# Mixture-of-experts stage of a transformer layer: from one-hot gathers over eight experts to 39 sorted token blocks

## The chip, the cores and the metric

The kernel is one program that runs on all 8 cores of one Trainium2 chip (two dies, cores 0 to 3 and 4 to 7). Each core works alone on its share of the data: there is no exchange between cores. The metric is device time in microseconds (us) of the slowest core, the median over runs. In this text PE is the matrix engine, DVE the vector engine, ACT the scalar engine, POOL the GpSimd engine with the queue of software-made DMAs, and SP the engine whose queue carries most other DMAs.

## The reference

One layer: `x = x + attention(layernorm(x))`, then `x = x + experts(layernorm(x))`. The input is 4 sequences of 4096 tokens with 1024 features; 16 heads of 64, rotary embedding, causal mask. The expert part, cut to what matters:

```python
scores = x @ router_w                       # 8 experts
probs = softmax(scores)
w, idx = top_k(probs, 2); w = w / sum(w)
one_hot = jax.nn.one_hot(idx, 8)
gate = einsum('bted,edf->btef', dispatched, gate_proj)   # 1024 -> 2816
up   = einsum('bted,edf->btef', dispatched, up_proj)     # 1024 -> 2816
acts = silu(gate) * up
expert_out = einsum('btef,efd->bted', acts, down_proj)   # 2816 -> 1024
y = einsum('bted,bte->btd', expert_out, expert_w)
```

A token takes part in two experts only. Core `2b+p` owns the 2048 tokens of sequence `b` that lie in the 128-row tiles `2i+p`, which makes 4096 pairs of a token and an expert per core. The weights of the experts are f32 in DRAM, 277 MB in all, and every core reads all of them.

## The kernel before, in words

Instructions are written out by hand, in one list for each engine (`Builder.emit`, keys T for PE, V for DVE, S for ACT, G for POOL, Y for SP). Each list runs in its order; between lists there are semaphores. `Builder.barrier` (line 68) makes every engine wait for all that has been issued. So what stands ahead of an instruction in its own list, a DMA issue that waits included, holds it up.

**Stage A** (from line 190): keys and values of all 4096 tokens, in 8 chunks of 512 (loop `c`, line 249). `ph1_load_stats` (line 219) loads four tiles of x for the next chunk on SP, sums them on DVE (line 231) and squares them on ACT (line 235); `ln_stats_newton` (line 153) is a chain of 23 tiny DVE operations. Then come the normalisation (line 267), PE transposes (line 279), the K matmuls (line 303, evacuated by ACT at line 308, behind the squares in ACT's list), the V matmuls (line 323), and the rotation of the keys (lines 342 to 354). The weights `wk_sb` and `wv_sb` come in by casting DMAs on POOL.

**Stage B** (from line 363): queries of the own 2048 tokens, in 8 pairs of tiles (loop `pr`, line 415). `wq_sb` is loaded by a casting DMA on POOL (line 380), the tiles `xq` by SP (line 400); the q matmuls are line 459. The queries go to DRAM (`qT_s`).

**Stage C** (from line 498): attention in 4 query groups `j` of 512 tokens by 16 heads, with 8j+8 key tiles for each head, taken in pairs. Scores are line 588, exp is line 597, mask line 605, times V line 620. After the heads of a group come four tiles each of output projection (line 679), residual, layernorm, store of the normalised tokens to `hTok_s` (line 710) and of the residual sum to `x2_s` (line 714), and then for each tile a router: PE transposes, `hTt` (line 738), a matmul with 8 columns (line 746) and a chain of twelve tiny DVE operations and one exp on ACT (lines 753 to 786) that picks two experts.

**Stage D** (from line 797): the experts, one after the other. The rank of each token among those of an expert comes from small matmuls with a triangular matrix (line 836). For each expert `build_gT` (line 909) writes a one-hot matrix `gT` of 2048 tokens by 768 slots, PE transposes it into `gS` (line 938), and matmuls with it gather the tokens (lines 966, 970) into `hgT`. 768 is the fixed room per expert (`CAP`). Then there are six chunks of the hidden size: gate (line 1002) and up (line 1016) matmuls with the weights standing and 768 slots moving, tanh (lines 1025, 1028), two products (lines 1032 to 1047), and the down matmuls (line 1064), added up in `dwacc` on DVE (line 1077). Last, matmuls with `gS` spread the result back to the tokens (line 1121) and DVE adds it into `acc` with the router weight (line 1138). Weights come in by casting DMAs (f32 in DRAM, bf16 in SBUF) that POOL issues two chunks ahead (`load_chunk`, line 859, and `load_dchunk`, line 879). With the last expert the residual is read back (line 1108) and the output is written (line 1152).

Of the kernel before, what the change touches and what calls it, by code (L numbers as in the profile page):

```python
# [8 lines left out]
F32 = mybir.dt.float32  # L9
BF16 = mybir.dt.bfloat16  # L10
AF = mybir.ActivationFunctionType
# [4 lines left out]
D = 1024  # L16
# [7 lines left out]
FCH = [(0, 4), (4, 4), (8, 4), (12, 4), (16, 4), (20, 2)]  # L24
CAP = 768
CT = 6
# [3 lines left out]
        "dXR", "dX2W", "dX2X", "dHW", "dWgt", "dMA", "dMB", "dMD", "dME", "dHR", "dX2R", "dX2S", "dOut", "dOu2")  # L30


class Builder:
# [34 lines left out]
    def barrier(self):  # L68
        snap = [(n, self.cnt[n]) for n in SEMS if self.cnt[n] > 0]
        for eng in "TVSGY":  # L70
            self.wait_only(eng, [(n, v) for n, v in snap if n != eng])
# [14 lines left out]
def build_program():  # L86
# [13 lines left out]
    gate6_d = nc.dram_tensor("gate6", [8, 5, 128, DT, 512], F32, kind="ExternalInput")  # L100
    gate4_d = nc.dram_tensor("gate4", [8, 128, DT, 256], F32, kind="ExternalInput")
    up6_d = nc.dram_tensor("up6", [8, 5, 128, DT, 512], F32, kind="ExternalInput")
    up4_d = nc.dram_tensor("up4", [8, 128, DT, 256], F32, kind="ExternalInput")
    down6_d = nc.dram_tensor("down6", [8, 5, 128, 4, D], F32, kind="ExternalInput")
    down4_d = nc.dram_tensor("down4", [8, 128, 2, D], F32, kind="ExternalInput")
    iota_d = nc.dram_tensor("iota768", [128, 768], F32, kind="ExternalInput")
# [10 lines left out]
    out_d = nc.dram_tensor("out", [2048, D], F32, kind="ExternalOutput")  # L117
# [3 lines left out]
    x2_s = nc.dram_tensor("x2s", [2048, D], F32, kind="Internal")  # L121

    st = ExitStack()
    with st:
# [7 lines left out]
        w_sb = E(nc.sbuf_tensor("w_sb", [128, OT, 8], F32))  # L132
        msel = E(nc.sbuf_tensor("msel", [128, OT, 8], BF16))
# [19 lines left out]
        def ln_stats_newton(ncols, co=0, extra=()):  # L153
# [34 lines left out]
            return b.c("V")  # L188

        with ExitStack() as sA:  # L190
# [58 lines left out]
            for c in range(NCH):  # L249
# [108 lines left out]
                ln1T_free = b.tt()  # L358

        b.barrier()  # L360

        with ExitStack() as sB:
# [52 lines left out]
            for pr in range(8):  # L415
# [76 lines left out]
                qTq_free = ("dQW", b.c("dQW"))  # L492

# [3 lines left out]
        with ExitStack() as sC:  # L497
# [15 lines left out]
            pr_sb = EC(nc.sbuf_tensor("pr_sb", [128, 8], F32))  # L513
            p2_sb = EC(nc.sbuf_tensor("p2_sb", [128, 8], F32))
            mk1 = EC(nc.sbuf_tensor("mk1", [128, 8], F32))
            mk2 = EC(nc.sbuf_tensor("mk2", [128, 8], F32))
            rr1 = EC(nc.sbuf_tensor("rr1", [128, 1], F32))
# [279 lines left out]
        with ExitStack() as sD:  # L797
# [32 lines left out]
            for i in range(OT):  # L830
                bank = pA[i % 2]
                wl = [("V", router_done), ("dC", dC4)]
                if i >= 2:
                    wl.append(rk_done[i - 2])
# [480 lines left out]
```

How the kernel before makes its waits and increments, by code:

```python
        def run(e, ws=tuple(ws), fn=fn, inc=inc, k=k):  # L57
            for s, v in ws:
                e.wait_ge(sems[s], v)
            ins = fn(e)
            if inc is not None and ins is not None:
                ins.then_inc(sems[inc], k)
```

## Time and profile before

| what | value |
|---|---|
| runs of the kernel | 5145.86, 5146.35 and 5313.22 us, median 5146.35 us |
| profiled execution, slowest core: span from first to last instruction | 5154.7 us |
| spans of the 8 cores in it | 5126.6 to 5154.7 us |
| PE, DVE, ACT, POOL busy in it | 3945.0, 2201.2, 1069.0, 88.0 us |

The profile is of one execution on the slowest of the cores, and its span is the only own time that it carries; it lies 8.35 us above the median of the runs. Times within it count from the first instruction. PE matmuls are pipelined, so a row of several matmuls ends later than the next one starts: their pace is read from the starts. "PEclk" is the clock that PE was granted, as a share of 2.4 GHz; half of it is the lower level, 1.2 GHz. A DMA's "us to landing" is the median from its issue until all of it has arrived.

### The profile page before, as it was taken

The page shows a single profiled execution, that of the slowest core. Times are in us where ns is not written, and L with a number is a line of the kernel's source. Part 1 is how long each engine was busy: PE and PEld are TensorE (multiplying, and loading weights), DVE is VectorE, ACT ScalarE, POOL GpSimd, SP SyncE. Part 2 cuts the span into 40 slices and gives each one's busy share as a digit, 9 for nine tenths or more (in the row PEclk, how much of TensorE's full clock was granted, in tenths as well). Part 3 has the DMA queues.
Part 4 walks back from the last instruction along what each step waited for, and adds up shares of the span by engine and source line. Part 5 has one row for each costly group of instructions (what it writes and reads, how often), then busy time and mean ns, then how long its engine had stood idle before and what let it go on. Part 6 is the DMA issues. An engine that isn't in the chain of part 4 may idle for free.

```text
span 5154.7 us, 50793 instructions; the slowest of 8 cores (5126.6 to 5154.7 us)
## 1 busy us (share of the span) xinstructions
PE 3945.0 (77%) x17416; PEld 1684.6 (33%) x17416; DVE 2201.2 (43%) x3872; ACT 1069.0 (21%) x1457; POOL 88.0 (2%) x156
## 2 busy tenths in 40 slices
PE   4666354548759876999639989898998989989896
PEld 1322231111111111111125445444544545444453
DVE  4565564543432233211334535355353544535355
ACT  1111112324424433455301011010100101011010
POOL 0000000000000000000000000000000000000000
PEclk8777665665655565555569989898998989989898
DMA  4110311010010001000042514243250422414143
GB/s 93 41 41 25 86 41 41 0 49 0 15 35 0 0 17 33 0 0 0 25 110 50 86 19 81 36 74 62 38 98 1 86 50 54 82 25 86 25 82 127
DMA packets 73194, 234.26 MB, mean 45 GB/s; under 512 B 6128, under 2 KB 34800, under 8 KB 56688
## 3 DMA queue, kind: packets, MB, share of 16 engines
q0 software_dynamic: 35936, 147.09, 16.5%
q1 hardware_dynamic: 37008, 83.94, 5.4%
q8 instruction: 145, 2.38, 0.2%
q14 instruction: 105, 0.86, 0.1%
HBM read 352.92 MB, written 25.17 MB: 73 GB/s over the span
## 4 chain that ended last, share of the span: by engine, by line
PE 66%; DVE 21%; issue 5%; DMA 5%; ACT 2%; DVEq 1%; SPq 0%; another core or an unknown queue 0%; ACTq 0%
PE aops L620 11%; PE sps L588 10%; PE pA L1064 9%; PE pA L1002 5%; PE pA L966 4%; PE pA L1016 4%; DVE rcs L632 4%; PE pA L1121 3%; PE pB L1002 3%; PE kqv L303 2%; PE pB L1121 2%; PE kqv L323 2%; PE pB L1016 2%; PE psT L938 2%; PE pB L970 2%
## 5 line engine op out<-in xcount | busy, mean ns | idle before, releaser
L597 ACT ACTIVATE p_sb<-sps 128x1024 bf16<-128x1024 f32 x640 | 644.8, 1023 | 622.8 <-PE sps L588 622.7
L620 PE MATMUL aops<-p_sb,v_sb 128*65 128x512 bf16 x1280 | 641.0, 623 | 7.5 <-DVE p_sb L605 7.5
L588 PE MATMUL sps<-qTc,kT_sb 64*128 64x512 bf16 x1280 | 610.1, 590 | 33.1 <-DMA qTc<-qTs 31.4
L605 DVE TENSOR_TENSOR p_sb<-p_sb,masks_sb 128x1024 bf16<-128x1024 bf16 x256 | 177.1, 692 | 859.2 <-ACT p_sb L597 859.2
L1064 PE MATMUL pA<-dbuf,act_sb 128*128 128x512 bf16 x2112 | 474.2, 380 | 90.5 <-DVE act_sb L1047 80.1
L1077 DVE TENSOR_TENSOR dwacc<-pA,dwacc 128x512 bf16<-128x512 f32 x480 | 332.0, 692 | 125.3 <-PE pA L1064 63.0
L1016 PE MATMUL pA<-hgT,ubuf 128*128 128x512 bf16 x1408 | 343.3, 388 | 36.6 <-DVE act_sb L1047 36.6
L1025 ACT ACTIVATE t_sb<-pA 128x512 bf16<-128x512 f32 x176 | 105.1, 597 | 1255.7 <-PE pB L1002 1201.5
L966 PE MATMUL pA<-gT,hTok 128*128 128x512 bf16 x1024 | 346.3, 389 | 10.9 <-DMA hTok<-hToks 6.8
L1002 PE MATMUL pA<-hgT,gbuf 128*128 128x512 bf16 x1408 | 332.6, 379 | 11.2 <-ACT hgT L978 11.2
L1032 DVE SCALAR_TENSOR_TENSOR gp_sb<-t_sb,pA 128x512 bf16<-128x512 bf16 x176 | 121.0, 687 | 497.5 <-ACT t_sb L1028 467.9
L1064 PEld LDWEIGHTS pA<-dbuf,act_sb 128*128 128x128 bf16 x2112 | 199.8, 98 | 354.7 <-issue 132.3
L620 PEld LDWEIGHTS aops<-p_sb,v_sb 128*65 128x65 bf16 x1280 | 140.1, 150 | 499.1 <-issue 499.0
L588 PEld LDWEIGHTS sps<-qTc,kT_sb 64*128 64x128 bf16 x1280 | 92.6, 108 | 481.1 <-issue 473.5
L632 DVE RECIPROCAL rcs<-aops 1x512 bf16<-1x512 f32 x64 | 214.5, 3352 | 62.4 <-PE aops L620 62.0
L975 ACT ACTIVATE hgT<-pA 128x512 bf16<-128x512 f32 x64 | 38.2, 597 | 931.7 <-PE pB L970 863.9
L914 DVE TENSOR_SCALAR gT<-iota_sb,rank_sb 128x768 bf16<-128x768 f32 x128 | 79.3, 620 | 323.0 <-PE pg L970 310.0
L970 PE MATMUL pB<-gT,hTok 128*128 128x256 bf16 x768 | 215.1, 280 | 0.0
L635 PE MATMUL bcps<-rcs,sel_sb 128*128 128x512 bf16 x64 | 36.3, 567 | 214.7 <-DVE rcs L632 214.7
L1016 PEld LDWEIGHTS pA<-hgT,ubuf 128*128 128x128 bf16 x1408 | 139.6, 99 | 173.3 <-issue 49.9
L1121 PE MATMUL pB<-dwacc,gS 128*128 128x512 bf16 x576 | 172.0, 411 | 30.4 <-DVE dwacc L1077 21.6
L938 PE MATMUL psT<-idb_sb,gT 128*128 128x128 bf16 x768 | 93.5, 298 | 123.1 <-DVE gS L944 110.6
(125 smaller groups left out, 3996.7 us busy)
## 6 DMA issues: line engine op xcount, KB each, us to landing
gbuf<-gate POOLq DMA_DIRECT2D x40, 1024.0 KB, 9.9
ubuf<-up POOLq DMA_DIRECT2D x40, 1024.0 KB, 15.1
dbuf<-down POOLq DMA_DIRECT2D x40, 1024.0 KB, 19.6
xbuf<-x SPq DMA_DIRECT2D x32, 512.0 KB, 5.3
xq<-xown SPq DMA_DIRECT2D x16, 512.0 KB, 5.8
xres<-xown SPq DMA_DIRECT2D x16, 512.0 KB, 4.4
x2s<-x_sb SPq DMA_DIRECT2D x16, 512.0 KB, 3.1
x2t<-x2s SPq DMA_DIRECT2D x16, 512.0 KB, 4.8
```

The lines of the kernel that those rows point to most:

```text
L588: b.emit("T", lambda e, k=k, pb=pb, kk2=kk2, po=po, fth=fth: e.matmul(sps[pb][:, kk2 * 512:(kk2 + 1) * 512], kT_sb[po:po + 64, fth, k * 12 ...
L597: b.emit("S", lambda e, pb=pb, ps4=ps4: e.activation(p_sb[:, 2 * ps4:2 * ps4 + 2, :], sps[pb][:, :], AF.Exp, scale=0.125), waits=wl, inc="S")
L620: b.emit("T", lambda e, k=k, h=h, ps4=ps4, kk2=kk2, ab=ab, nk=nk: e.matmul(aops[ab][0:65, :], v_sb[:, k, h * 65:(h + 1) * 65], p_sb[:, 2 * ...
L632: return e.reciprocal(rcs[0:1, :], aops[ab][64:65, :])
L938: b.emit("T", lambda e, ti=ti, ct=ct, q8=q8, psT4=psT4: e.transpose(psT4[:, q8 * 128:(q8 + 1) * 128], gT[:, ti, ct * 128:(ct + 1) * 128], ...
L966: b.emit("T", lambda e, ti=ti, dt=dt, q=q: e.matmul(pA[q][:, :], hTok[:, ti, dt * 128:(dt + 1) * 128], gT[:, ti, 0:512], start=(ti == 0), ...
L970: b.emit("T", lambda e, ti=ti, dt=dt, pbq=pbq: e.matmul(pbq[:, 0:256], hTok[:, ti, dt * 128:(dt + 1) * 128], gT[:, ti, 512:768], start=(ti ...
L1002: b.emit("T", lambda e, gb=gb, buf=buf, fl=fl, dt=dt, pp=pp, w0=w0, w1=w1: e.matmul(pp[gb][:, 0:w1 - w0], gbuf[buf][:, dt, fl * 128:(fl + ...
L1016: b.emit("T", lambda e, buf=buf, fl=fl, dt=dt, upp=upp, w0=w0, w1=w1: e.matmul(upp[:, 0:w1 - w0], ubuf[buf][:, dt, fl * 128:(fl + 1) * 128 ...
L1064: b.emit("T", lambda e, bank=bank, fl=fl, stile=stile, dh=dh, nf=nf, buf=buf: e.matmul(pA[bank][:, :], act_sb[:, fl, stile * 128:(stile + ...
L1077: b.emit("V", lambda e, bank=bank, stile=stile, dh=dh: e.tensor_add(dwacc[:, stile, dh * 512:(dh + 1) * 512], pA[bank][:, :], dwacc[:, sti ...
L1121: b.emit("T", lambda e, ct=ct, ti=ti, dh=dh, pp=pp: e.matmul(pp[:, :], gS[:, ct, ti * 128:(ti + 1) * 128], dwacc[:, ct, dh * 512:(dh + 1) ...
```

## The change

Only the expert stage and what feeds it are changed.

* The weights are laid out on the host as `gu0` to `gu5` (a chunk of 512 hidden columns of gate and up, 1024 rows of 8192 numbers, one row for each expert and partition; `gu5` has 4096) and `dn` (1024 rows of 22528). `precast` casts them to bf16 copies in DRAM (`gu_s`, `dn_s`) with 64 DRAM-to-DRAM DMAs on POOL, at most two in flight: three after each chunk of stage A, one after each pair of stage B, one after each head of the groups j = 1 and 2 of stage C. The barriers don't wait for them.
* The router chain of each tile becomes one copy of the 8 logits into `lg`. The choice is made for all 2048 tokens at once at the start of stage D: counts, sorted positions, and for each of 39 blocks of 128 slots (each block has one expert) the lists `gidx` (token of each slot), `widx` (row of the weights), `sidx` (row of the output) and `wsc` (weight).
* The 39 blocks form three lanes of 13 consecutive blocks; the order of work goes round the lanes (`blk_of`). Each lane has one buffer of gate and up weights (2 MB) and one of down weights (5.8 MB). Where a block has the same expert as the block before in its lane, 2^20 is added to the indices, which is past the bound, so that the rows aren't fetched and the buffer stays as it is.
* Tokens are gathered by an indirect DMA per block, transposed once, and stay in SBUF. Gate and up: 6 chunks by 39 blocks, with the tokens standing and 512 weight columns moving. The product is transposed on PE and goes to DRAM (`actT_s`). Down: 39 blocks of 44 matmuls; the result is scaled on DVE and added into the output by an indirect DMA that adds, one at a time.
* The residual sum is stored straight into the output, which has 128 more rows for empty slots.

The core of the diff:

```diff
+        pieces = [(gu_s[c], gu_d[c], e * 128, 0, 8192 if c < 5 else 4096, c) for c in range(NCK) for e in range(8)]
+        pieces += [(dn_s, dn_d, e * 128, hh * 11264, hh * 11264 + 11264, 6) for e in range(8) for hh in range(2)]
+        def precast(n):
+            for _ in range(n):
+                i = pc_n[0]
...
+                wl = [b.tt()] + ([pc_tok[i % 2]] if pc_tok[i % 2] else [])
+                b.emit("G", lambda e, dst=dst, src=src, r0=r0, c0=c0, c1=c1: e.dma_start(
+                    dst[r0:r0 + 128, c0:c1], src[r0:r0 + 128, c0:c1]), waits=wl, inc=nm, k=16)
@@ end of each chunk of stage A, of each pair of stage B, of each head of stage C
+                precast(3)
+                precast(1)
+                    if j in (1, 2):
+                        precast(1)
@@ stage C, output rows and router
-                        x2_s[slot * 128:(slot + 1) * 128, :], x2_sb[:, xp, :]),
+                        out_d[slot * 128:(slot + 1) * 128, :], x2_sb[:, xp, :]),
-                    b.emit("V", lambda e: e.reduce_max(
-                        rr1[:, 0:1], bcps[:, 0:8], axis=AX.X, negate=True),
-                        waits=[rmm], inc="V")
...
+                    b.emit("V", lambda e, slot=slot: e.tensor_copy(lg[:, slot, :], bcps[:, 0:8]),
+                           waits=[rmm], inc="V")
@@ stage D
+            def load_gw(k):
+                c, s = k // NB, k % NB
...
+                if s == 0:
+                    wl = wl + pc_done(c)
+                if k >= NL:
+                    wl.append(mm_w[k - NL])
+                b.emit("G", lambda e, c=c, s=s, l=l, w_=w_: e.indirect_dma_start(
+                    gw[l][:, 0:w_], None, gu_s[c][:, :], OFF(widx[:, blk_of(s):blk_of(s) + 1], 0),
+                    bounds_check=bound(e, 1023), oob_is_err=False), waits=wl, inc=nm, k=16)
...
+            for k in range(KG):
...
+                wl = [gw_w[k], xt_w[s]]
+                if k >= 2:
+                    wl += [gp_w[k - 2], ac_w[k - 2]]
+                for dt in range(DT):
+                    for gu in range(2):
+                        b.emit("T", lambda e, s=s, i2=i2, dt=dt, gu=gu, w_=w_, pp=pp: e.matmul(
+                            pp[i2][:, 0:w_], xT[s][:, dt, :],
+                            gw[s % NL][:, (2 * dt + gu) * w_:(2 * dt + gu + 1) * w_],
...
+                if k + NL < KG:
+                    load_gw(k + NL)
+                if k >= 1:
+                    acttrans(k - 1)
+                if c == 0 and s + 2 < NB:
+                    xtrans(s + 2)
+                    if s + 4 < NB:
+                        gather_x(s + 4)
+                if c == NCK - 1:
+                    if s == 21:
+                        load_dw(0)
+                    if s == 32:
+                        load_dw(1)
...
+            load_dw(2)
+            for s in range(NB):
+                wl = [dw_w[s], ab_w[s]] + (ev_w[s - 2] if s >= 2 else [gp_w[KG - 2 + s], ac_w[KG - 2 + s]])
+                for ft in range(FT):
+                    for dh in range(2):
+                        b.emit("T", lambda e, s=s, ft=ft, dh=dh, pd=pd: e.matmul(
+                            pd[dh][:, :], aTb[s % 3][:, ft * 128:(ft + 1) * 128],
...
+                if s + NL < NB:
+                    load_dw(s + NL)
+                    load_ab(s + NL)
+                b.emit("G", lambda e, s=s, bk=bk: e.indirect_dma_start(
+                    out_d[:, :], OFF(sidx[:, bk:bk + 1], 0), ysb[s % 4][:, :], None,
+                    bounds_check=bound(e, 2175), compute_op=ALU.add),
+                    waits=[ev_w[s][0], sc_w[s - 1]] if s >= 1 else [ev_w[s][0]] + dX2_all, inc="dOu0", k=16)
```

`load_dw(s)` has the same form with the rows of `dn_s` and waits for the down matmuls of block s-3. `acttrans(k)` is four PE transposes (two in the last chunk), one ACT copy and one store on SP; `xtrans(s)` is eight PE transposes and two DVE copies; `load_ab(s)` is a plain load on SP.

## Rows read from the trace of the kernel before

**Rows 1.** The page: its first line.
```profile
span 5154.7 us, 50793 instructions; the slowest of 8 cores (5126.6 to 5154.7 us)
```
**Rows 2.** Stages A to D, one expert: busy us of each engine, PEclk, DMA, GB/s.
```profile
0.00:514.00 514.00, 301.31 (x1344) 134.32 (x1344) 279.79 (x568) 81.25 (x129) 3.89 (x8) 0.80 0.21 50
514.00:794.00 280.00, 121.30 (x704) 78.11 (x704) 157.14 (x440) 47.20 (x96) 0.53 (x1) 0.61 0.24 61
794.00:2618.00 1824.00, 1321.88 (x3136) 284.10 (x3136) 612.81 (x1056) 705.20 (x752) 1.59 (x3) 0.57 0.05 16
2618.00:5154.00 2536.00, 2200.51 (x12232) 1188.04 (x12232) 1151.48 (x1808) 235.34 (x480) 81.98 (x144) 0.94 0.34 64
2968.00:3276.00 308.00, 273.87 (x1512) 147.84 (x1512) 140.49 (x220) 29.43 (x60) 10.24 (x18) 0.94 0.32 57
```
**Rows 3.** Timeline of PE in stage D: start, us, instructions.
```profile
2965.63 0.61 PE L938 MATMUL psT<-idb_sb,gT 128*128 128x128 bf16 x8
...
3066.08 10.52 PE L1064 MATMUL pA<-dbuf,act_sb 128*128 128x512 bf16 x48 [1.65 <-DVE act_sb L1047]
3076.44 1.89 PE L1002 MATMUL pA<-hgT,gbuf 128*128 128x512 bf16 x8
3078.17 1.04 PE L1002 MATMUL pB<-hgT,gbuf 128*128 128x256 bf16 x8
```
**Rows 4.** Instruction groups of stage D, costliest first: ACT, DVE, POOL.
```profile
L1025 ACT ACTIVATE t_sb<-pA 128x512 bf16<-128x512 f32 x176 | 105.1, 597 | 1255.7 <-PE pB L1002 1201.5 <-DVE gp_sb L1036 54.1
...
L1043 DVE TENSOR_TENSOR act_sb<-gp_sb,pA 128x512 bf16<-128x512 bf16 x176 | 121.1, 688 | 42.8 <-PE pB L1016 23.5 <-DVE gp_sb L1036 0.5
...
L870 POOL DMA_DIRECT2D gbuf<-gate x48 | 28.5, 594 | 4141.1 <-PE pA L1064 2298.2 <-issue 1842.9
```
**Rows 5.** The page's DMA issues: size, median us to landing.
```profile
gbuf<-gate POOLq DMA_DIRECT2D x40, 1024.0 KB, 9.9
ubuf<-up POOLq DMA_DIRECT2D x40, 1024.0 KB, 15.1
...
x2t<-x2s SPq DMA_DIRECT2D x16, 512.0 KB, 4.8
...
out<-x2t SPq DMA_DIRECT2D x16, 512.0 KB, 2.8
...
gbuf<-gate POOLq DMA_DIRECT2D x8, 512.0 KB, 6.2
```
**Rows 6.** DMA queues in stage D: packets, MB, share of 16 engines.
```profile
q0 software_dynamic: 35072, 138.42, 31.3%
```
**Rows 7.** Timeline of ACT in one chunk of stage A.
```profile
236.13 1.03 ACT L235 ACTIVATE dump<-xbuf 128x1024 f32<-128x1024 f32 x1 [1.01 <-DMA xbuf<-x]
...
237.19 0.67 ACT L308 ACTIVATE kT_sb<-kqv,bk_sb 128x512 bf16<-128x512 f32 x1
```
**Rows 8.** From stage A to B: the chain in order of time; PE's timeline.
```profile
514.74 24.30 DMA xq<-xown
...
553.34 3.57 PE L459 MATMUL qps<-lnq,wq_sb 128*128 128x256 bf16 x16 [0.78 <-DVE lnq L441]
```
**Rows 9.** Timeline of ACT in the router of group j = 3.
```profile
2595.46 0.27 ACT L756 ACTIVATE pr_sb<-bcps,rr 128x8 f32<-128x8 f32 x1 [9.61 <-DVE rr L753]
2601.78 0.27 ACT L756 ACTIVATE pr_sb<-bcps,rr 128x8 f32<-128x8 f32 x1 [6.05 <-DVE rr L753]
```
**Rows 10.** Start of stage D: timelines of SP and PE.
```profile
2619.29 0.43 SPq L821 DMA_DIRECT2D onesf_sb<-onesf  x1
...
2676.35 0.58 PE L966 MATMUL pA<-gT,hTok 128*128 128x512 bf16 x1 [6.83 <-DMA hTok<-hToks]
```
**Rows 11.** Timeline of DVE at the end of stage C.
```profile
2531.83 1.23 DVE L668 TENSOR_TENSOR x_sb<-xres,bo_sb 128x1024 f32<-128x1024 f32 x1 [3.94 <-DMA xres<-xown]
...
2616.96 0.17 DVE L783 TENSOR_TENSOR mk<-msel,pr_sb 128x8 f32<-128x8 bf16 x1
2617.24 0.23 DVE L786 TENSOR_SCALAR w_sb<-mk,rr 128x8 f32<-128x8 f32 x1
```

More of the change, by code:

```diff
@@ L68, in barrier @@
     def barrier(self):
-        snap = [(n, self.cnt[n]) for n in SEMS if self.cnt[n] > 0]
+        snap = [(n, self.cnt[n]) for n in SEMS if self.cnt[n] > 0 and not n.startswith("dPc")]
         for eng in "TVSGY":
@@ L794, in build_program @@
+        dHW_all = b.c("dHW")
+        lg_ready = b.vv()
         sKV.close()
@@ new lines, in build_program, with V @@
+            iot128 = rc[:, 96:224]
+            def V(fn, *waits):
+                b.emit("V", fn, waits=[b.vv()] + list(waits), inc="V")
+                return b.vv()
+            S3 = [128, OT, 8]
+            mx = small([128, OT])
+            pr = small(S3)
+            tv = small(S3)
+            m1 = small(S3)
+            m2 = small(S3)
+            mvv = small([128, OT])
+            p2m = small([128, OT])
+            wc = small([128, 2, OT])
+            Mb = small([128, 128], BF16)
@@ new lines, in build_program @@
+            for q in range(3):
+                V(lambda e, q=q: e.tensor_copy(wh[:, :, :], wc[:, :, :]))
+                if q < 2:
+                    V(lambda e: e.tensor_copy(wr[:, :, :], wh[:, :, :]))
+                    V(lambda e: e.tensor_tensor(wc[:, :, :], wc[:, :, :], wr[:, :, :], ALU.subtract))
+                V(lambda e, q=q: e.tensor_tensor(
+                    Rt[:, :, (3 + q) * NB:(4 + q) * NB], ohb, bl(wh[:, :, :].rearrange("p k t -> p (k t)"), SBk), ALU.mult))
+            for k in range(32):
+                b.emit("T", lambda e, k=k: e.matmul(pg[0][:, 0:NR], ohr[:, k, :], Rt[:, k, :],
+                                                    start=(k == 0), stop=(k == 31)),
+                       waits=([b.vv()] if k == 0 else ()), inc=("T" if k == 31 else None))
@@ new lines, in bound, with gather_x @@
+            def bound(e, v):
+                if v not in bnd:
+                    bnd[v] = e.alloc_register(f"bnd{v}")
+                    e.reg_mov(bnd[v], v)
+                return bnd[v]
+            xg_w = {}
+            xtr_w = {}
+            xt_w = {}
+            mm_w = {}
+            gw_w = {}
+            dw_w = {}
+            gp_w = {}
+            th_w = {}
+            ac_w = {}
+            tr_w = {}
+            cp_w = {}
+            st_w = {}
+            ab_w = {}
+            def gather_x(s):
+                nm = f"dXg{s % 4}"
+                wl = [gidx_w, ("dHW", dHW_all)]
+                if s >= 4:
+                    wl.append(xtr_w[s - 4])
+                b.emit("G", lambda e, s=s: e.indirect_dma_start(
+                    xg[s % 4][:, :], None, hTok_s[:, :], OFF(gidx[:, blk_of(s):blk_of(s) + 1], 0),
+                    bounds_check=bound(e, 2047), oob_is_err=False), waits=wl, inc=nm, k=16)
+                xg_w[s] = (nm, b.c(nm))
@@ L1278 @@
     onesf = np.ones((128, 128), BFD)
-    gate6, gate4 = fprep6(gate), fprep4(gate)
-    up6, up4 = fprep6(up), fprep4(up)
-    down6, down4 = dprep6(down), dprep4(down)
     rwR = np.ascontiguousarray(rw.reshape(DT, 128, 8).transpose(1, 0, 2))
```

761 lines of the change are left out of this document (331 added, 430 removed), and 4 rows, old and new, of the table SEMS.

## The prediction

> **What bounds the kernel now.** I read the span first [rows 1], then busy time by stage [rows 2], then inside the costliest stage its PE timeline [rows 3], the groups [rows 4] and the DMAs [rows 5, 6]. The experts (stage D) take 2536 us, half of the span, and PE is busy for 2200.5 of them at a granted clock of 0.94; within one expert it is 273.9 of 308. So PE bounds this stage at nearly the upper of its two levels (2.4 GHz): 48 matmuls of 512 columns start in 10.36 us [rows 3], 0.216 us each. It can only get shorter by fewer columns or fewer gaps. DMA isn't the bound: the casting queue's packets take 31.3% of the 16 engines [rows 6]. In stages A and B (514 and 280 us) DMA is busy 21% and 24%, in C (1824 us) 5%: there is room for the casts.
>
> **The change part by part.**
>
> *Columns.* Before, an expert streams 614,400 columns (from the loops), eight 4.92 million, with 768 slots each. After: gate and up 39 x 8 x 2 x 2816 = 1.757 million, down 39 x 22 x 1024 = 0.879, transposes 0.15; 2.79 in all, 43% fewer. In time: one block of a chunk is 16 x 0.216 = 3.46 us and four transposes 0.30 (half of the 0.61 for eight, [rows 3]), 3.76. In the first chunk eight more transposes make 4.37, in the last, half wide, it is 1.88. So 156 x 3.76 + 39 x 4.37 + 39 x 1.88 = 830 us. Down: 44 x 0.216 = 9.50 us a block, 371 in all. What must fit beside a block: ACT a tanh and a copy, 2 x 0.6, and DVE two products, 2 x 0.69 [rows 4]. The chain tanh, product, product is 2.0 us and some 0.4 of handing over; the transposes that wait for it stand in PE's list behind the next block's 3.46 us, so the wait costs nothing, and next to nothing in the last chunk (about 1.5 us against 1.73). If it came late, the matmuls of the block after would queue behind it. The stores of the product on SP (128 KB) have three buffers, 11 us, against 2.8 us for 512 KB [rows 5]: hidden.
>
> *Loads.* Counted from the reference's fixed inputs, a core's 4096 pairs fill 34 to 37 blocks, and 9 or 10 of the 39 loads of a chunk are real (three at the start, seven at changes of expert). POOL issues the load for block k+3 when block k is through, so 2 x 3.76 = 7.5 us remain. A load reads 2.1 MB; the nearest row that reads as much lands in 9.9 us [rows 5], so PE stalls 2.4. At a chunk's start three follow each other 6.0 us apart: stage D's casts read 277 MB (twice the 138.42 MB written) in 31.3% of 2536 us, 349 GB/s while busy [rows 2, 6]. The third is there after 21.9 us and wanted after 15.0: 6.9. A chunk loses 6.9 + 7 x 2.4 = 24, five 119. The last chunk's loads read 1 MB, 6.2 us [rows 5], against 3.8: about 22. Two down loads of 5.8 MB (20.4 us by the same rate and the same 3.9 of latency) are put ahead of small loads in this queue, which are wanted after 5.6 us: 2 x 15 = 30. Sum 171. Bounds: 0, if all land within 7.5 us; some 180 more, if each takes the 15.1 us of a DMA with another ahead of it. I take the row of equal bytes read. In the down part 19.0 us remain against 20.4: 7 x 1.4, three us for each adding store that stands ahead, and 7 for one adjacent pair: 37.
>
> By the Trainium skill, DMA: Bandwidth & Descriptors, section Anatomy of one DMA, a DMA from POOL takes 2.0 us and its bytes at 436 GB/s: 6.8 us for 2.1 MB, as an estimate. The row has 9.9 us, with all eight cores loading; by the page nearly all stalls would go, by the row they stay.
>
> *Indirect DMAs.* None is in this trace. 234 gate/up loads, 39 gathers, 39 down loads and 39 stores stand in POOL's list, skipped rows or not. What POOL spends on one lies between 0.59 us (a plain issue, [rows 4]) and 5.2 (the distance of two landings of 1 MB, 15.1 - 9.9, which bounds the making of its descriptors, [rows 5]). I take under 1.9, the row of the issue being the nearer: 128 rows are few. Then nothing is added, even in the last chunk. At 5.2: 406 us in place of 194 in the first chunk, 0.83 more per block in the next four, 2.8 in the last, 449 in all. The adding store reads and writes 512 KB: 2.8 us (a write alone) to 12.4 (two reads of 4.8 and a write, [rows 5]); I take 7.6. It waits for the store before it, and the down load after the next queues behind; under 9.5 us a block it is hidden, at 12.4 it costs 39 x 2.9 = 113. After the last block come scaling and one store, 10 us.
>
> *Start of stage D.* Before, the last small operation ends at 2617.5 [rows 9, 11] and the first gather matmul starts at 2676.4 [rows 10]. After: constants (6 us: three issues of 0.43 [rows 10] and at most the 4.8 in which a tile of 512 KB lands, [rows 5]), then the choice of experts: some 67 small DVE operations 0.28 apart [rows 11], 19 us; wide ones of 11,600 elements at 1.23 us per 1024, 14 us [rows 11]; 32 PE matmuls of 234 columns at the lower clock, since PE has been idle, 6; other 6: 45 us. Gathers and the first load: 15. Together 66 (45 to 110).
>
> Stage D after: 66 + 830 + 171 + 371 + 37 + 10 = 1485, against 2537 from 2617.5 to the end: -1052.
>
> *Router in stage C.* Tiles follow each other 6.3 us apart [rows 9]; without eleven operations 0.28 apart and ACT's round trip 3.4 of it go. Three of four tiles in four groups, and the last chain: -45 (-55 to -30).
>
> *Casts.* A piece reads 4.2 MB, 12.0 us by the rate above; all 64 take 794 us of the time between 110 us (the end of the first chunk: 514 less seven of some 58, an estimate) and the end of group j = 2, and barriers don't wait for them. PE never waits for them directly, but two lists do. (1) In stage A three pieces (36 us) start as a chunk ends, when SP loads the next tiles. Contended, SP's queue brought its 2.5 MB (two tables and a tile) in 24.3 us [rows 8], 4.9 us a tile; the fourth tile comes 7 us later. ACT squares it ahead of the first K evacuation, and that stands right behind the squares already [rows 7]: 6 chunks x 7 = 42 (0 to 115, if every tile took the 24.3). (2) At the end of A POOL's list holds `wq_sb` behind piece 23, which waits for piece 21; 3 x 12 us of casts and the 4.2 MB load itself make it land some 57 us after 514, against the first q matmul at 553.3 [rows 8]: +18 (0 to 60). In stage B two us for each of eight pairs, +15 (0 to 60); in C 12 at the ends of two groups, 5 at its start, +17.
>
> By the Trainium skill, HBM Reference, section Specifications, two cores share 716 GB/s, 358 each. The 349 GB/s of [rows 6] agree for reading. But a cast piece writes 2.1 MB to DRAM as well, so by the page it takes 17.6 us, as an estimate; `wq_sb` would be some 17 us later and the sum about 4160.
>
> *The sum.* 5154.7 - 1052 - 45 + 17 + 42 + 18 + 15 = 4150 in the profiled execution's time. Its span lies 8.35 us above the median, so 4140 for the median.
>
> **The rivals.** (a) POOL is the new bound: 3.5 to 5.2 us for an indirect DMA. For it: 16 KB rows may need as many descriptors as the casts of [rows 5]; against it: 0.59 us of issue. 3.5 us costs 79 in the first chunk and 41 in the last, 4260; 5.2 gives 4590. (b) Casts from DRAM to DRAM are two to three times slower than into SBUF, 24 to 35 us a piece. Nothing of that kind is in the trace; for it: each byte crosses DRAM twice. `wq_sb` would be issued at 110 + 22 x 24 = 638 to 880 us in place of 514: 4280 to 4510. (c) Rows past the bound are fetched after all: 450 MB and 225 MB at 349 GB/s make 1290 + 645 us in place of 1001 + 408: 4666. That is the change not doing what it says. (d) The real loads are hidden: they land within 7.5 us, since the source is half as wide and needs no cast. Only the two down loads stall: 4140 - 178 = 3962. (The formula of the Trainium skill's page DMA: Bandwidth & Descriptors, weighed above, would give this case.) (e) The other side: POOL's list sets the whole stage. 351 indirect DMAs at T us give 5146 + 47 - 2537 + 76 + 351 T = 2732 + 351 T; from T = 6.9 on the change is not faster, at 8 it is 5540. For it: POOL makes a list of rows in software, and a skipped load may cost as much as a real one; against it: 5.2 us bounds a DMA of 1 MB.
>
> **How the numbers follow.** Forecast 0.54 (3960 to 4340 by its own bounds), (a) 0.12, (b) 0.11, (c) 0.05, (d) 0.10, (e) 0.08. The range 3950 to 4480 takes the forecast, (d), and most of (a) and (b). A measurement of this kernel tells about 2%, 103 us, from no change. All cases but (e) are faster by more; of (e) 0.02 lies within 2%: faster 0.92, same 0.02, slower 0.06.
>
> **What would show it.** Right: stage D some 1490 us long, first matmul of gate and up about 66 us after the last group; blocks 3.8 us apart with gaps of 2 to 7 us at real loads and about 15 after the down loads; down blocks 9.5 apart; POOL's indirect issues under 1.9 us; the first q matmul some 18 us later than before against the end of A; chunks of A 7 us longer. Wrong: PE waiting for `gw` at every block (a, c or e), an adding store of over 9.5 us, chunks of A or the start of B longer by tens of us (b).

## The result, and the profile after

The change makes the kernel faster, by less than forecast: 4684.8 us (median of four runs) against 5196.6 for the kernel before beside it; a ratio of 0.899, 95% interval 0.884 to 0.915, and, run again, 0.904 (0.890 to 0.917). 4140 was forecast, with a range to 4480: the time lies outside it (the lowest run is 4595.1). Two of the first four runs, the profiled one among them, had cores at a lower granted clock (mean 0.66 to 0.67 in that profile, 0.70 to 0.71 in the one shown here, which is of the kernel run again), so ratios are of the other runs.

First the page's first line (it answers to [rows 1]), then the busy times by stage, to be set against [rows 2]. The six stretches are stage A, stage B, stage C, and stage D in three parts: start, gate and up, down. Each begins with the first DMA issue or matmul of its own.

```profile
span 4609.3 us, 37281 instructions; the slowest of 8 cores (4536.7 to 4609.3 us)
```

```profile
core 6: us, PE busy (x) PEld busy (x) DVE busy (x) ACT busy (x) POOL busy (x), PEclk, DMA share, GB/s
0.00:850.00 850.00, 320.17 (x1320) 138.59 (x1344) 281.67 (x568) 80.71 (x129) 15.59 (x31) 0.68 0.55 82
850.00:1239.00 389.00, 110.28 (x704) 72.00 (x704) 157.14 (x440) 47.41 (x96) 5.02 (x10) 0.61 0.51 103
1239.00:3036.00 1797.00, 1303.32 (x3093) 284.89 (x3136) 582.07 (x880) 701.05 (x736) 17.81 (x35) 0.57 0.36 56
3036.00:3100.00 64.00, 7.64 (x50) 5.91 (x52) 31.68 (x88) 0.31 (x1) 7.11 (x7) 0.53 0.21 64
3100.00:4128.00 1028.00, 866.58 (x4817) 448.71 (x4899) 326.68 (x542) 238.18 (x468) 266.73 (x269) 0.92 0.44 149
4128.00:4609.00 481.00, 440.37 (x1681) 184.25 (x1713) 54.96 (x78) 0.04 (x1) 99.57 (x75) 0.81 0.69 181
```

Stage D fell from 2537 to 1573 us, as the change meant. But A grew from 514 to 850 and B from 280 to 389, with the same instructions on every compute engine: DVE is busy in A for 281.7 us now and was for 279.8 [rows 2]. So A and B take 445 us longer, nearly all of it waiting (PE is busy 19 us longer in A, at a granted clock of 0.68 for 0.80). Their DMA share more than doubled, from 0.21 and 0.24 to 0.55 and 0.51: the casts are there. The groups of DMA issues say what they do to the loads beside them (the last number is the median from issue to landing, us; `gus<-gu` are the casts, one line of it a piece). First the x tiles of before, then the change:

```profile
xbuf<-x SPq DMA_DIRECT2D x32, 512.0 KB, 5.3
```

```profile
gus<-gu POOLq DMA_DIRECT2D x40, 2048.0 KB, 28.0
xbuf<-x SPq DMA_DIRECT2D x32, 512.0 KB, 57.0
xq<-xown SPq DMA_DIRECT2D x16, 512.0 KB, 14.1
```

One chunk of A follows, engine by engine from the timeline, at the place that [rows 7] show of before. POOL issues two pieces as the chunk ends (222.9) and the third when one has landed (247.1); SP issues the next four x tiles behind the first two (226.4).

```profile
222.93 1.03 POOL L214 DMA_DIRECT2D gus<-gu  x2 [90.83 <-PE shf L374]
247.09 0.50 POOL L214 DMA_DIRECT2D gus<-gu  x1 [23.13 <-DMA gus<-gu]
```

```profile
226.38 6.83 SPq L259 DMA_DIRECT2D xbuf<-x  x4
```

```profile
289.71 1.03 ACT L267 ACTIVATE dump<-xbuf 128x1024 f32<-128x1024 f32 x1 [96.24 <-DMA xbuf<-x]
...
294.53 1.25 ACT L340 ACTIVATE kT_sb<-kqv,bk_sb 128x512 bf16<-128x512 f32 x2
```

```profile
295.34 9.91 PE L335 MATMUL kqv<-ln1T,wk_sb 128*128 128x512 bf16 x32 [54.61 <-ACT kT_sb L340]
```

ACT stands 96 us at the first square, 63 us behind its load's issue; then all four tiles are there, and the first K evacuation follows 4.8 us later. The K evacuations queue behind the squares in ACT's list, and PE, with both K banks full, waits 54.6 us for them. That is the path the prediction named, with a price many times larger. The next chunk's tables are issued at 340.4 us, 116 behind this one's, where 58 lay between two chunks before.

### The profile page after: what moved, and what is told of

Same layout as the page of the kernel before. It is cut to its first block, busy times and chain, and to the rows that moved or that the text cites. A ratio compares the mean times of both kernels' runs of the same rounds, so it can differ in the third digit from the quotient of the medians.

```text
span 4705.2 us, 37465 instructions; the slowest of 8 cores (4619.5 to 4705.2 us)
## 1 busy us (share of the span) xinstructions
PE 3235.3 (69%) x11848; PEld 1181.3 (25%) x11848; DVE 1433.3 (30%) x2596; ACT 1067.2 (23%) x1430; POOL 411.4 (9%) x427
## 4 chain that ended last, share of the span: by engine, by line
PE 49%; DMA 17%; another core or an unknown queue 14%; DVE 12%; issue 4%; ACT 2%; DVEq 0%; SPq 0%; POOL 0%; ACTq 0%; POOLq 0%
PE aops L647 12%; PE sps L615 11%; PE pg L1129 7%; PE pu L1129 7%; DMA ffn<-gus,ffn 7%; DVE rcs L659 5%; PE pg L1175 3%; PE pu L1175 3%; PE kqv L335 3%; DMA out<-ffn,ffn 2%; DMA xres<-xown 2%; DMA qTs<-qTq 2%; DMA ffn<-dns,ffn 2%; PE qps L492 1%
## 5 line engine op out<-in xcount | busy, mean ns | idle before, releaser
L1129 PE MATMUL pg<-ffn,ffn 128*128 128x512 bf16 (+1 forms) x1872 | 778.7, 421 | 89.8 <-DMA ffn<-gus,ffn 89.7
L1129 PE MATMUL pu<-ffn,ffn 128*128 128x512 bf16 (+1 forms) x1872 | 779.0, 421 | 0.0
L1175 PE MATMUL pg<-ffn,ffn 128*128 128x512 bf16 x858 | 365.0, 425 | 19.6 <-DMA ffn<-dns,ffn 19.6
L1140 DVE SCALAR_TENSOR_TENSOR ffn<-ffn,pg 128x512 bf16<-128x512 bf16 (+1 forms) x234 | 150.5, 643 | 734.8 <-ACT ffn L1136 734.8
L335 PE MATMUL kqv<-ln1T,wk_sb 128*128 128x512 bf16 x512 | 152.2, 471 | 313.8 <-ACT kT_sb L340 308.3
L1175 PE MATMUL pu<-ffn,ffn 128*128 128x512 bf16 x858 | 365.0, 425 | 0.0
L1046 POOL DMA_INDIRECT ffn<-gus,ffn x234 | 231.3, 989 | 800.7 <-PE psA L1096 673.4
L1129 PEld LDWEIGHTS pg<-ffn,ffn 128*128 128x128 bf16 x1872 | 206.5, 110 | 319.0 <-issue 310.5
L1129 PEld LDWEIGHTS pu<-ffn,ffn 128*128 128x128 bf16 x1872 | 206.5, 110 | 221.7 <-issue 213.3
L267 ACT ACTIVATE dump<-xbuf 128x1024 f32<-128x1024 f32 x32 | 32.9, 1028 | 625.5 <-DMA xbuf<-x 623.6
L1144 DVE TENSOR_TENSOR ffn<-ffn,pu 128x512 bf16<-128x512 bf16 (+1 forms) x234 | 150.5, 643 | 38.8 <-DVE ffn L1140 34.8
```

What stands on the lines that cost most here:

```text
L335: b.emit("T", lambda e, bank=bank, ft=ft, dt=dt: e.matmul(kqv[bank][:, :], wk_sb[:, dt, ft * 128:(ft + 1) * 128], ln1T[:, dt, :], start=(d ...
L1046: b.emit("G", lambda e, c=c, s=s, l=l, w_=w_: e.indirect_dma_start(gw[l][:, 0:w_], None, gu_s[c][:, :], OFF(widx[:, blk_of(s):blk_of(s) + ...
L1129: b.emit("T", lambda e, s=s, i2=i2, dt=dt, gu=gu, w_=w_, pp=pp: e.matmul(pp[i2][:, 0:w_], xT[s][:, dt, :], gw[s % NL][:, (2 * dt + gu) * w ...
L1140: b.emit("V", lambda e, i2=i2, w_=w_: e.scalar_tensor_tensor(gp_sb[i2][:, 0:w_], t_sb[i2][:, 0:w_], 1.0, pg[i2][:, 0:w_], ALU.add, ALU.mul ...
L1144: b.emit("V", lambda e, k=k, i2=i2, w_=w_: e.tensor_tensor(act_sb[k % 3][:, 0:w_], gp_sb[i2][:, 0:w_], pu[i2][:, 0:w_], ALU.mult), waits=[ ...
L1175: b.emit("T", lambda e, s=s, ft=ft, dh=dh, pd=pd: e.matmul(pd[dh][:, :], aTb[s % 3][:, ft * 128:(ft + 1) * 128], dw[s % NL][:, ft * 1024 + ...
```

## The experiments

Stage lengths of all runs, in us, each from one profile on its slowest core, with the stages cut as above (gate and up, which no run but the last touches, take 1017 to 1045 us, and 1094 in the run with rows of 1024, whose core had a granted clock of 0.84 there for the usual 0.92 to 0.95: such differences in stage D are no effect of an edit). A of the change itself takes 808 to 863 us on its eight cores and 872 in the last run, where it is untouched: tens of microseconds in A and B are spread, hundreds are not.

| kernel | A | B | C | start of D | gate, up | down | span |
|---|---|---|---|---|---|---|---|
| before | 514 | 280 | 1824 | 2536 (all of D) | | | 5154.7 |
| the change | 850 | 389 | 1797 | 64 | 1028 | 481 | 4609.3 |
| casts in rows of 2048 | 705 | 385 | 1805 | 61 | 1031 | 456 | 4442.9 |
| casts in rows of 1024 | 633 | 375 | 1792 | 62 | 1094 | 447 | 4403.4 |
| casts in C, contiguous | 515 | 284 | 1932 | 64 | 1024 | 471 | 4290.4 |
| casts in C, rows of 2048 | 515 | 277 | 1902 | 63 | 1022 | 473 | 4252.2 |
| three pieces mid-chunk | 739 | 394 | 1804 | 65 | 1017 | 435 | 4454.2 |
| placed, contiguous | 516 | 267 | 1771 | 65 | 1033 | 452 | 4105.1 |
| placed, contiguous, again | 516 | 284 | 1782 | 63 | 1028 | 451 | 4123.7 |
| placed, rows of 2048 | 514 | 280 | 1776 | 63 | 1037 | 447 | 4117.8 |
| placed, stores later | 514 | 280 | 1779 | 66 | 1045 | 446 | 4129.5 |
| nearly no loads in D | 872 | 422 | 1804 | 64 | 859 | 386 | 4406.8 |

**The change again.**

> The changed kernel once more, nothing edited; the reference of the three runs beside it. Both theories: 4600 to 4700 us, stage A about 870 us (514 before), stage B about 410 (280 before), chunks of A 117 to 119 us apart, an x tile of SP's queue landing in about 57 us while casts run. Stage D is looked at for the step of the prediction that gave 1485 us: at 0.216 us per matmul of 512 columns it would come out at about 1490, at the 0.262 us of the first profile at about 1600.

Measured 4652.5 us (median), 4610.8 at the lowest; the rows are those above. It is the reference for the rest.

**Casts in short rows.** The edit changes only which rectangle of the same matrix a piece is:

```diff
-pieces = [(gu_s[c], gu_d[c], e * 128, 0, 8192 if c < 5 else 4096, c) for c in range(NCK) for e in range(8)]
+pieces = [(gu_s[c], gu_d[c], r, 512 if c < 5 else 256, c0, c0 + 2048, c)
+          for c in range(NCK) for r in range(0, 1024, 512 if c < 5 else 256)
+          for c0 in range(0, 8192 if c < 5 else 4096, 2048)]
...
-    dst[r0:r0 + 128, c0:c1], src[r0:r0 + 128, c0:c1])
+    dst[r0:r0 + nr, c0:c1], src[r0:r0 + nr, c0:c1])
```

> The same 64 casts at the same places, with the same bytes, but each piece is a rectangle with rows of 2048 columns (8 KB read, 4 KB written) in place of a contiguous stretch. Theory 1 (the DMA engines take turns between queues packet by packet, and a packet of a contiguous cast lasts some 4 us): SP's packets wait for short ones now, an x tile lands in 10 to 20 us, chunks of stage A come back to 60 to 75 us, A to about 600, B to about 310, the whole to 4200 to 4350 us. Rival (bytes: the casts take the DRAM rate, whatever their shape): x tiles still 50 to 60 us, A still about 870, the whole within 40 us of the unchanged kernel.

> The casts at the places of the change, in rows of 1024 columns (4 KB read, 2 KB written), half of those of the run with short rows. Theory 1: an x tile's landing falls again, from 26 us to 14 to 20, A from 705 to 600 to 650 us, the whole 4370 to 4430. Rival (what was left there is bytes, not packets): x tiles stay at 24 to 28 us, A at about 700, the whole at 4430 to 4490.

Rows of 2048: 4475.7 us (4442.7 at the lowest), a ratio of 0.864 (0.856 to 0.873); A 705. Rows of 1024: 4389.6 (4374.4), 0.851 (0.839 to 0.864); A 633. The x tiles land sooner, first with rows of 2048, then of 1024:

```profile
xbuf<-x SPq DMA_DIRECT2D x32, 512.0 KB, 26.2
```

```profile
xbuf<-x SPq DMA_DIRECT2D x32, 512.0 KB, 20.4
```

So the shape alone moves A by 145 and 217 of the 336 us that it had lost, and for that part the rival (bytes, whatever the shape) is out. Theory 1 had asked for more of the first run (tiles in 10 to 20 us, A about 600, B about 310, the whole below 4350); the second came out as expected, but for a tile just above 20 us. The queues' packets show how. Each pair of rows is a window of 16 us behind a chunk's first loads (queue and kind: packets, MB out, share of 16 engines): first before the change, without casts; then the change; then rows of 2048 and of 1024.

```profile
q1 hardware_dynamic: 864, 2.62, 64.7%
```

```profile
q0 software_dynamic: 48, 1.57, 88.3%
q1 hardware_dynamic: 22, 0.05, 2.4%
```

```profile
q0 software_dynamic: 412, 1.69, 77.2%
q1 hardware_dynamic: 253, 0.48, 21.1%
```

```profile
q0 software_dynamic: 619, 1.27, 67.1%
q1 hardware_dynamic: 335, 0.72, 24.8%
```

Before, SP's six loads move all their 864 packets in the window; in the change 22. The casts lose little: in the placed version below, in a window of 16 us in which pieces run without such loads, the casting queue moves as many packets:

```profile
q0 software_dynamic: 48, 1.57, 91.0%
```

Windows of 32 us at the same places are less coarse: 3.15 to 3.41 MB out beside the loads, 3.51 to 3.60 without, 3 to 12% less. So it isn't a rate shared by bytes, by which both queues would slow alike. Per packet of SP's queue 48/22 = 2.2, 412/253 = 1.6 and 619/335 = 1.8 packets of the casting queue went through, though these grew from 2 KB to 33 KB out: the counts are those of two queues that take turns by packets, at nearly the same ratio whatever a packet holds (1.8 to 2.1, 1.5 to 1.6 and 1.8 to 2.0 at other chunks of the three runs). A packet of the contiguous cast holds an engine for 0.883 x 16 x 16 / 48 = 4.7 us, one in rows of 2048 for 0.48. By the Trainium skill, DMA: Bandwidth & Descriptors, section Queues, rings and completion order, each engine goes round between queue rows and drains a packet before it switches. These rows agree with the turns, not quite with one for one; the rule was not weighed in the prediction.

What it does not explain is B: 385 and 375 us with short rows against 389, with an `xq` tile at 17.0 and 14.5 us against 14.1. With one piece per pair, a load waits at most about a piece's length in either shape; that is an argument, and no run tells it apart.

**All casts behind the heads of stage C.**

```diff
-                precast(3)
...
-                precast(1)
...
-                    if j in (1, 2):
-                        precast(1)
+                    precast(1)
```

> No casts in stages A and B; one piece behind each of the 64 heads of stage C instead, contiguous as in the change. Both theories: A about 514 and B about 280 us as before the change, so some 480 us of the time are won back. Theory 1: C's loads for a group (query tiles, residual tiles) land 15 to 60 us later in four groups, so C is up to 80 us longer; the whole 4130 to 4250 us. A third theory (the time of A and B is lost for another reason than the casts, such as cores that wait for each other) would leave A and B above 600 and 350.

> Both edits: all casts behind the heads of stage C, in rows of 2048 columns. Theory 1: C's loads wait less than with contiguous pieces, the whole 10 to 60 us less than with contiguous pieces in C, 4100 to 4200 us. Rival (bytes): the same as with contiguous pieces within 15 us.

Contiguous 4290.3 us (4249.7), ratio 0.828 (0.819 to 0.837); rows of 2048 4250.1 (4229.9), 0.823 (0.814 to 0.832). A and B are back at 515 and 284: the casts are the whole of what they lost, and the third theory is out. Both came out above what was expected, since C grew by 135 and 105 us over the change's, where 80 at most was expected. The short rows are 20 to 40 us better, as theory 1 had it, but the intervals overlap, so that stays undecided here. The heads of the first group are 13 us long, pieces that follow each other take 19 us each (POOL's issues, nearly all of which wait for the piece two before, are 18.6 to 20.8 us apart there), and the pieces queue into the group's end. SP's issues of the first group's residual tiles, each of which waits for the work on the one before (17 us apart before), show it:

```profile
1038.48 0.33 SPq L687 DMA_DIRECT2D xres<-xown  x1
1092.79 0.44 SPq L687 DMA_DIRECT2D xres<-xown  x1
1164.39 0.33 SPq L687 DMA_DIRECT2D xres<-xown  x1
1180.72 0.34 SPq L687 DMA_DIRECT2D xres<-xown  x1
```

Steps of 54 and 72 us, then 16 again, when the pieces have drained. In the second group the first step is 54 us, too, in the third and fourth 20 and 34.

**One edit of place.** Stage A's three pieces move from the chunk's end to behind its second K group, nothing else.

```diff
                     kqv_free[bank] = b.ss()
+                    if ft == 1:
+                        precast(3)
...
-                precast(3)
```

> The changed kernel with one edit: stage A's three pieces per chunk are issued behind the second K group in place of the chunk's end. Nothing else moves, so bytes, shapes, and counts per chunk are the same. Theory 1: three pieces of 20 to 23 us end some 20 to 25 us behind the chunk's end, and only that much reaches the next chunk's loads: chunks of 75 to 90 us in place of 116, A about 640 to 720 us (850), the whole 4400 to 4490. Rival (a cast costs the same wherever it lies): A still about 850.

4455.7 us (the lowest of three, and the profiled one), inside the range that was expected; A 739 us. The place alone is worth 111 us, so the rival falls, but A is 19 us above what was expected. Chunks now alternate, 132.6, 57.9, 132.4 and 58.3 us from table issue to table issue. ACT's squares of the first long one (x tiles issued at 108.5 us) and the pieces on POOL:

```profile
86.75 0.50 POOL L214 DMA_DIRECT2D gus<-gu  x1 [19.65 <-DMA gus<-gu]
123.75 0.50 POOL L214 DMA_DIRECT2D gus<-gu  x1 [36.49 <-PE kqv L335]
127.44 0.50 POOL L214 DMA_DIRECT2D gus<-gu  x1 [3.19 <-DMA gus<-gu]
155.41 0.50 POOL L214 DMA_DIRECT2D gus<-gu  x1 [27.48 <-DMA gus<-gu]
```

```profile
134.69 1.03 ACT L267 ACTIVATE dump<-xbuf 128x1024 f32<-128x1024 f32 x1 [58.01 <-DMA xbuf<-x]
159.49 1.03 ACT L267 ACTIVATE dump<-xbuf 128x1024 f32<-128x1024 f32 x1 [23.66 <-DMA xbuf<-x]
193.03 1.03 ACT L267 ACTIVATE dump<-xbuf 128x1024 f32<-128x1024 f32 x1 [32.38 <-DMA xbuf<-x]
```

The third piece of the chunk before (86.75) is still running when the tiles are issued: the wait that ends at 127.44 is for it. The tiles are late. But PE's second K group, which triggers the next pieces, needs neither them nor an evacuation, and is on time. So three more pieces start on top of the late loads, and only the chunk after that finds the queue empty.

**Placed casts.** Two pieces per chunk behind the second K group of A, none in B, and in C behind the first 8, 10, 15 and 15 heads of the four groups, so that no load of SP's queue is under way.

```diff
                     kqv_free[bank] = b.ss()
+                    if ft == 1:
+                        precast(2)
...
-                precast(3)
...
-                precast(1)
...
-                    if j in (1, 2):
+                    if h < (8, 10, 15, 15)[j]:
                         precast(1)
```

> Casts in rows of 2048 columns, placed where no load of SP's queue is under way: two pieces per chunk of stage A behind the second K group (the x tiles and tables have landed by then, some 43 us of the chunk are left), none in stage B, and in stage C one behind each of the first 8, 10, 15 and 15 heads of the four groups, so that the last piece has ended (22.7 us each) when a group's residual tiles are read. Theory 1 (the cost is what the casts do to loads that run beside them): A about 515 to 540, B 280 to 290, C 1795 to 1815, D about 1555: 4140 to 4190 us. Rival (any overlap with a cast costs, wherever it lies, since DRAM is shared): A above 600, the whole 4250 or more.

> The same places with the contiguous pieces of the change. Theory 1: within 30 us of the one with short rows, since nothing stands behind the long packets; rival (the shape of the packets costs by itself): 50 us or more above it.

> The placed, contiguous casts once more, beside the later stores on the same chip: 4090 to 4130 us.

Rows of 2048: 4119.4 and 4135.9 us. Contiguous: 4120.8 (4106.7), ratio 0.801 (0.793 to 0.809), and again 4122.5 (4110.4), 0.799 (0.793 to 0.804). A and B take what they did before any casts, C 1771 to 1782. Fewer of the 64 pieces lie in A and B than in the change (16 and none for 24 and 8), so the sum of bytes there is smaller; but DMA moves more per microsecond in A than in the change (0.74 of the engines' time and 115 GB/s, for 0.55 and 82), and A loses 2 us by it:

```profile
0.00:515.50 515.50, 299.21 (x1320) 134.75 (x1344) 279.77 (x568) 81.44 (x129) 12.08 (x24) 0.80 0.74 115
```

So it was not the bytes moved beside the stage but the loads that the pieces lay on. The shape no longer matters: the contiguous pieces are 13 us below the short rows at the lowest runs, which is inside their spread. With short rows the time came out just below the 4140 to 4190 us expected. This version beats both kernels, by 20% and by 11%.

**Stage D: loads taken away.** The weight loads behind the first three of each kind are bounded to row 0; later experts are computed with stale weights. The first pair of lines is of the gate and up loads, the second of the down loads.

```diff
-    bounds_check=bound(e, 1023), oob_is_err=False), waits=wl, inc=nm, k=16)
+    bounds_check=bound(e, 1023 if k < NL else 0), oob_is_err=False), waits=wl, inc=nm, k=16)
...
-    bounds_check=bound(e, 1023), oob_is_err=False), waits=wl, inc=nm, k=16)
+    bounds_check=bound(e, 1023 if s < NL else 0), oob_is_err=False), waits=wl, inc=nm, k=16)
```

> The changed kernel with its weight loads of stage D bounded to row 0 behind the first three of each kind, so that nearly nothing is read (the products of the later experts are made with stale weights); everything is issued as before. It measures the load stalls by themselves, which the prediction put at 171 us in gate and up and 37 in down. Theory: gate and up go from 1028 to 870 to 900 us, down from 481 to 400 to 430, the whole 4390 to 4460. Rival (the gaps come from POOL's issues, waits for the product, or the adding stores): less than 60 us of stage D goes.

Gate and up 859 us, down 386: 169 and 95 us less than in the change; 4435.1 us in all (4408.3). The rival is out; both parts came out shorter than was expected (870 to 900, 400 to 430). The waits of PE for gate and up loads (us in total, times, longest), in the change over the first chunk, the next four and the last, and without loads over the last chunk:

```profile
PE pu L1129 <- DMA ffn<-gus,ffn: 9.4, 1, 9.4
...
PE pg L1129 <- DMA ffn<-gus,ffn: 94.2, 39, 4.9
...
PE pg L1129 <- DMA ffn<-gus,ffn: 37.3, 5, 17.5
```

```profile
PE pg L1129 <- DMA ffn<-gus,ffn: 31.1, 2, 15.9
```

94.2 us over 39 waits is 2.4 us each, the forecast's number; the two down loads ahead of small loads cost 31.1 by themselves, for 2 x 15. The busy times of gate and up and of down without loads hold the rest; the last row is down with loads, in the placed version below:

```profile
3161.00:4020.60 859.60, 820.04 (x4898) 433.34 (x4899) 325.85 (x542) 238.19 (x467) 267.34 (x269) 0.98 0.22 65
4020.60:4406.80 386.20, 370.69 (x1716) 167.74 (x1716) 54.98 (x78) 0.38 (x1) 99.64 (x75) 0.98 0.62 136
```

```profile
3652.50:4105.00 452.50, 384.43 (x1681) 170.50 (x1713) 54.97 (x78) 0.13 (x1) 99.56 (x75) 0.93 0.75 205
```

PE is busy for 820 and 371 us at a granted clock of 0.98, near the upper of its two levels; in the change it is 867 at 0.92 and 440 at 0.81, for the same matmuls. In gate and up the difference is the loads': on all eight cores of the change the clock is 0.92 to 0.95, and 0.98 on all eight without loads. So a part of what the loads cost comes not as a wait but as a lower granted clock in a stage in which PE stands at times; whether PE's gaps or the traffic itself lowers it, no run tells. The waits that went (141 less 43 that stay), the slower matmuls (47), and PE's waits for gathered tokens (20 us before, 8 now) make 157 of the 169, and the rest isn't accounted for.

In down the 95 us are not all the loads'. Only cores 6 and 7 of the change, the profiled one among them, ran it at 0.81 and 0.82; the other six, with the same loads, had 0.93 to 0.94, were busy for 380 to 385 us, waited 38 to 55 and took 436 to 455, and the placed version is like them. Against 386 us the loads cost 50 to 69 us there, most of it waits; the rest of the 95 is the clock of two cores in this execution, and its cause is not known.

**Adding stores one block later.** In the placed version POOL stands at the wait for the adding store before (238.6 us over 27 waits, up to 21.7) with the next weight load behind it. Here the load of the next block goes ahead.

```diff
-                b.emit("G", lambda e, s=s, bk=bk: e.indirect_dma_start(
-                    out_d[:, :], OFF(sidx[:, bk:bk + 1], 0), ysb[s % 4][:, :], None,
...
+                if s >= 1:
+                    add_out(s - 1)
+            add_out(NB - 1)
```

> The placed, contiguous casts, and in the down part each adding store is put one block later in POOL's list, behind the next block's weight load, so that POOL no longer stands at the wait for the store before (17 to 21 us, some eight times, after a real down load) while the next load is queued behind it. Theory (the down part's stalls, 95 us in place of the 37 predicted, come half from this waiting): down falls from 452 to 405 to 435 us and the whole to 4065 to 4095. Rival (they come from the 5.8 MB loads' own landing): down within 10 us of 452, the whole unchanged.

4133.8 us (4119.5), ratio 0.800 (0.793 to 0.807), the same as without; down 446 us. My theory fell. POOL's wait didn't go, and PE's for the down loads changed little; first with the later stores, then the placed version on the same chip:

```profile
POOL out L1172 <- DMA out<-ffn,ffn: 266.4, 33, 19.9
...
PE pg L1184 <- DMA ffn<-dns,ffn: 40.6, 7, 9.5
```

```profile
POOL out L1191 <- DMA out<-ffn,ffn: 244.3, 28, 23.0
...
PE pg L1175 <- DMA ffn<-dns,ffn: 50.1, 6, 11.6
```

What is left is six or seven waits of 6 to 8 us. In the placed version beside it, five of the six blocks that wait start 24 to 27 us behind the issue of their load (3929.65 to 3954.18, say), and POOL issued these loads only 1 to 4 us behind the end of the block that freed the buffer; the sixth load queues behind another of them. So it is mostly the 5.8 MB themselves, which land that much after the two blocks (19 us) in which the load was to be hidden, and POOL's lateness is the smaller part.

## Why the prediction was wrong, point by point

Against its own sum of 4150, the profiled 4609 is 459 more: A +294 (850 for 556), B +76 (389 for 313), C +1 (1797 for 1796), D +88 (1573 for 1485).

- **The step that failed is "Casts", its size in stage A and B.** "The fourth tile comes 7 us later" priced an x tile beside casts at the 4.9 us of [rows 8], where SP's loads ran beside casts into SBUF. It took 57 us, and the fourth tile came some 55 us later for the 7. The mechanism was the one named (tile, square, K evacuation, PE), and the trace shows it link by link; the size was off by eight (336 us for 42), and outside the bound of 115 that was given, since that bound too came from [rows 8]. What was not seen is that a contiguous piece from DRAM to DRAM goes in packets of 33 KB out, while those of the casts before carry 4 KB [rows 6], and that the queues take turns by packets. The runs with short rows show that two fifths to two thirds of A's loss (145 and 217 of 336 us) hang on that; three pieces moved to the middle of the chunk give back 111; and two in that place cost nothing, so all of it hangs on where the casts lie and how many lie there.
- **`wq_sb`, +18.** The first q matmul came 85 us behind A's end (849.9 to 935.3), against 39 before: +46. `wq_sb` was issued 24 us behind A's end, behind piece 23 as the prediction had it, and landed 46.5 us later, at 920.3: 70 us behind A's end for the 57 forecast. But SP's first `xq` tile, read at 921.1, was just as late, and its normalization stands between it and the matmul. The chain of waits has it as one long step (DVE's st is the tile's reader):

```profile
848.99 71.99 another core or an unknown queue
921.07 1.19 DVE st L437
...
935.28 9.23 PE qps L492 x64
```

  The pairs added 63 where 15 stood. It is the same failed step.
- **The price of a piece, 12.0 us.** Alone it is near that: with pieces 26 us apart, in the third group of the placed version, one lands in 13.0 us (median of six), and the quickest of the second group in 14.5. But pieces that follow each other pile up. The first row is the third group; then the second (issues 17 us apart) and the first (13, then 19 us apart):

```profile
gus<-gu POOLq DMA_DIRECT2D x6, 2048.0 KB, 13.0
```

```profile
DMA to landing us min/median/max: 14.5/29.6/37.9
```

```profile
DMA to landing us min/median/max: 19.5/34.9/38.0
```

  Two in flight that land after 38 us are 19 us each, as are the pieces in the run with all casts in C, 1.6 times the 12.0. Three such pieces are 57 us, an estimate from these rows, and a chunk of A is 58 us long: they could not have ended in the 36 us that the prediction gave them, nor fit beside the loads at any place of the chunk, as the run with three in the middle shows. Rival (b), 24 to 35 us a piece, was not it either, though its time (4280 to 4510) came nearer than the forecast: what was slow above all was what lay beside the casts. The 17.6 us that the prediction estimated from the Trainium skill, HBM Reference, section Specifications, lie between the 13.0 alone and the 19 in a row.
- **Columns and PE, 830 and 371.** Right: 820 and 371 busy where the loads are taken away. With the loads PE is busy 867 and, on six of the eight cores, 380 to 385, at a lower granted clock; that term was missing.
- **Loads, 171 and 37.** In gate and up 141 us of waits are found (9.4 + 94.2 + 37.3) for the 171, with the 2.4 us per load; the slower matmuls, which had no term, fill the gap, so that 1028 us against 1001 is in part luck. In down 37 was too small: the loads cost 50 to 69 us on the six cores of the change at the usual clock (waits of 38 to 55), and waits are 35 to 69 in the other runs; a down load lands later than the 20.4 us taken. The profiled core took 481 us by its clock of 0.81. The three us for the store ahead, part of that term, aren't shown by the later stores.
- **POOL, rivals (a), (c) and (e).** An indirect load costs POOL 0.99 us, a store 1.60, under the 1.9 taken, so (a) and (e) are out; skipped rows are not fetched, since the stage's two parts took 1028 and 481 us and not 1290 and 645, so (c) is out. (d) is out by the 141 us of waits.

```profile
L1046 POOL DMA_INDIRECT ffn<-gus,ffn x234 | 231.6, 990 | 733.0 <-PE psA L1096 617.1
```

- **Adding store, 7.6 us.** It lands in 6.9 (median), and is hidden when no down load stands ahead of it.
- **Start of D, 66, and the router.** 64 us; router tiles follow each other 2.7 us apart (3026.72, 3029.46), where the 6.3 of [rows 9] less 3.4 gives 2.9. C came out within a microsecond of its sum, which may hide errors that cancel.

With the casts laid beside no load the kernel takes 4107 to 4121 us, 19 to 33 us under the forecast of 4140. That this is so near is in part luck: in its profile A, B and C are 40, 46 and 25 us below the sum, which had priced casts there, and D is 66 above it. So the casts in A and B carried 370 of the 459 us, and stage D, with its loads and its clock, the other 88.

## What to carry to other kernels

Background traffic is priced by what it does to the loads beside it, not by its own bytes: look at what one of its packets holds an engine for, and at which waits of the path have a load under way just then. A mean DMA share of 21% says that there is room in the stage, not that there is room at the moment of issue; put the transfer behind the landing of the stage's loads, with so little of it that it ends before the next ones start (two pieces to a chunk did, three didn't). If it can't be placed, cut it into short rows: that alone gave back 145 to 217 us of A here.

## What the runs showed of the hardware

A DMA queue with contiguous DRAM-to-DRAM casts left another queue of the same engines 22 of 864 packets in 16 us, and lost 3 to 12% of its own pace. An overrun of some 20 us in the mid-chunk run made chunks alternate between 58 and 132 us. A cast piece that landed in 13.0 us alone took 19 in a row. And the loads of stage D showed up twice, as waits and as a lower granted clock (0.92 to 0.95 for 0.98) in the matmuls between them.
